# Two-layer graph attention: the turn of the probabilities and the O product two slots behind, part of the turns by VectorE blocks and a bounce through DRAM

## The edit

Item j's probabilities are now turned, and its O product made, in slot j+2 instead of j+1 (item 59 and those after it stay at j+1), and the residual follows one slot later than that; for this prob has two buffers, v and x_bias three. For 13 items (9, 13, ... 57, the second layer-1 item of each quad) the four TensorE transposes of prob are left out: DVE turns 32x32 blocks at the end of the item's own slot, SyncE (SP) writes them to DRAM and reads them back in four pieces, ACT makes the hi half and POOL the lo half from what was read. All 32 layer-0 results now take the way over blocks and DRAM, none the TensorE; six more buffers for them lie where the weights were. The order begins with 8 items of layer 0 and ends with 6 of layer 1 (6 and 4 before). The addition of the variance's constant moves from POOL to DVE, and two pairs of small DVE instructions (reciprocal, negative mean) become one each.

```diff
-    order = [(0, b) for b in range(6)] + [(1, 0), (1, 1)]
-    for b in range(6, graphs, 2):
-        order += [(0, b), (0, b + 1), (1, b - 4), (1, b - 3)]
-    return order + [(1, b) for b in range(graphs - 4, graphs)]
+    order = [(0, b) for b in range(8)] + [(1, 0), (1, 1)]
+    for b in range(8, graphs, 2):
+        order += [(0, b), (0, b + 1), (1, b - 6), (1, b - 5)]
+    return order + [(1, b) for b in range(graphs - 6, graphs)]
...
-    TURNED = range(4, B - 2)
-    IN_PLACE = range(6, 58)
-    UNTURNED = [k for k, (layer, b) in enumerate(ORDER) if layer == 1 and b not in TURNED]
+    IN_PLACE = range(0, 57)
+    EXTRA = 59
+    BY_BLOCKS = [k for k in range(8, 58) if k % 4 == 1]
+    TURNS = [sum(j not in BY_BLOCKS for j in range(k + 1)) for k in range(ITEMS)]
...
+    def turn_slot(j):
+
+        return j + 2 if j < EXTRA else j + 1
+
+    def y_slot(j):
+
+        return turn_slot(j) + 1
...
+    def normal_early(k):
+
+        return [it for it in at(lambda j: y_slot(j) + 1, k) if not prompt(it.n)]
...
+    def beta_slot(j):
+
+        return y_slot(j) + 1
+
+    def mid_blocks(k):
+
+        return [it for it in at(lambda j: beta_slot(j) + 1, k) if it.layer == 0]
+
+    def mid_read(k):
+
+        return [it for it in at(lambda j: max(beta_slot(j) + 1, POS[1, ORDER[j][1]] - 7), k) if it.layer == 0]
+
+    def by_blocks(it):
+
+        return it.n in BY_BLOCKS
+
+    def rank(it):
+
+        return BY_BLOCKS.index(it.n)
...
+        x_mid = [w_in[l, w] for l, w in [(0, w) for w in FACTORS] + [(1, "WqT"), (1, "WkT")]]
+        p_mid = [w_in[1, "WvT"], w_in[1, "Wo"]]
...
-        prob = sb("prob", [P, LC, L])
+        v_hi = [sb(f"v_hi{i}", [P, LC, D], F32R) for i in range(3)]
+        v_lo = [sb(f"v_lo{i}", [P, LC, D], F32R) for i in range(3)]
+        prob = [sb(f"prob{i}", [P, LC, L]) for i in range(2)]
...
+                if by_blocks(it):
+                    i, r = rank(it) % 2, rank(it)
+                    sp.wait_ge(p_blocks_done, r + 1)
+                    if r >= 2:
+                        sp.wait_ge(p_lo_done, r - 1)
+                    sp.dma_start(p_bounce_in[i], p_blocks[:]).then_inc(p_bounced[i], DMA)
+                    sp.wait_ge(p_bounced[i], (r // 2 + 1) * DMA)
+                    for b in range(QUADS):
+                        sp.dma_start(quads(p_mid[i])[b * QUAD:(b + 1) * QUAD], p_bounce_out[i][b]
+                                     ).then_inc(p_loaded[i], DMA)
...
+            def turn(it):
+
+                wait_items(pe, prob_done, it)
+                if it.n == EXTRA:
+                    wait_items(pe, h_lo_done, item(PAIRED.stop - 1))
+                elif it.n > 0:
+                    pe.wait_ge(pt_lo_done, TURNS[it.n] - 1)
+                transpose4(pt_bank(it), prob[it.n2]).then_inc(pt_psum, 1)
+
+            def o_bank_free(it):
+
+                if it.n == 1:
                     pe.wait_ge(w_lo_done, A_READY[1])
-                if n == UNTURNED[TURNED.start]:
-                    pe.wait_ge(centred_done, IN_PLACE.stop)
-                    pe.wait_ge(square_done, IN_PLACE.stop)
-                pe.wait_ge(mid_done, later.b + 1)
-                transpose4(ps_xt, x_mid[later.b4]).then_inc(xt_psum, 1)
+                if it.n - 2 in IN_PLACE:
+                    wait_items(pe, centred_done, it, lag=2)
+                    wait_items(pe, square_done, it, lag=2)
+                else:
+                    wait_items(pe, y_done, it, lag=2)
...
+                if by_blocks(it):
+                    pe.wait_ge(p_lo_done, rank(it) + 1)
+                else:
+                    pe.wait_ge(pt_lo_done, TURNS[it.n])
...
+            def average(it):
+
+                pt_ready(it)
+                wait_items(pe, v_lo_done, it)
+                o_bank_free(it)
+                product(o_bank(it.n), *pt_of(it), v_hi[it.n3], v_lo[it.n3]).then_inc(o_psum, 1)
...
-                it, before = item(k), item(k - 1)
+                it = item(k)
+                for old in turned(k):
+                    if k == old.n + 2 and not by_blocks(old):
+                        turn(old)
                 project_next(k)
                 if k == 1:
                     combine_weights(1, 0)
-                if before is not None:
-                    wait_items(pe, prob_done, before)
-                    transpose4(ps_pt, prob).then_inc(pt_psum, 1)
+                for old in turned(k):
+                    if k == old.n + 1 and old.n != EXTRA:
+                        turn(old)
...
-                for n in next_x(k):
-                    if n in UNTURNED:
-                        transpose_mid(item(n), n)
...
-                elif before is not None:
-                    wait_items(pe, pt_lo_done, before)
-                    wait_items(pe, v_lo_done, before)
...
+                for old in turned(k):
+                    if k == LAST:
+                        average_beside_last(old)
                     else:
-                        wait_items(pe, y_done, before, lag=1)
-                    product(o_bank(k - 1), pt_hi, pt_lo, v_hi[before.n2], v_lo[before.n2]).then_inc(o_psum, 1)
+                        average(old)
...
-                if it.layer == 1 and it.turned:
-                    act.wait_ge(turned_loaded[it.b2], it.due * QUADS)
+                if it.layer == 1:
...
+            def high_half_of_pt(it):
+
+                if by_blocks(it):
+                    act.wait_ge(p_loaded[rank(it) % 2], (rank(it) // 2 + 1) * DMA * QUADS)
+                    wait_items(act, o_psum, it, lag=1)
+                    nc.scalar.activation(by_block(pt_hi), of_blocks_2(p_mid[rank(it) % 2]),
+                                         ACT.Copy).then_inc(pt_hi_done, 1)
+                    return
+                act.wait_ge(pt_psum, TURNS[it.n])
+                nc.scalar.activation(pt_of(it)[0][:], pt_bank(it)[:], ACT.Copy).then_inc(pt_hi_done, 1)
...
                     if x_first(n, k):
                         high_half_of_x(item(n))
+                for old in turned(k):
+                    if k == old.n + 2 and not by_blocks(old):
+                        high_half_of_pt(old)
+                for old in normal_early(k):
+                    normalise(old)
+                for old in turned(k):
+                    if by_blocks(old):
+                        high_half_of_pt(old)
                 if next_h(k) is not None:
                     high_half_of_h(item(next_h(k)), next_h(k))
-                if before is not None:
-                    high_half(before, pt_psum, pt_hi[:], ps_pt[:], pt_hi_done)
-                if old is not None:
-
-                    wait_items(act, mean_done, old)
-                    square_rows(old, k - 2, 0)
-                    square_rows(old, k - 2, 1).then_inc(square_done, 1)
+                for old in turned(k):
+                    if k == old.n + 1 and old.n != EXTRA:
+                        high_half_of_pt(old)
+                for old in summed(k):
+                    square_of(old)
...
-                low_half(it, pt_hi_done, pt_lo[:], ps_pt[:], pt_hi[:], pt_lo_done)
+                hi, lo = pt_of(it)
+                low_half(it, pt_hi_done, lo[:], pt_bank(it)[:], hi[:], pt_lo_done)
+
+            def variance(it):
+
+                wait_items(dve, square_done, it)
+                nc.vector.tensor_scalar(var_eps[it.n2][:], square_sum[it.n2][:], D * EPS, None,
+                                        ALU.add).then_inc(var_done, 1)
...
+            def invert(it):
+
+                wait_items(dve, prob_done, it)
+                nc.vector.reciprocal(row_inv[it.n2][:], row_sum[it.n2][:]).then_inc(inv_done, 1)
...
-                mean_of(it, 0)
-                mean_of(it, 1).then_inc(mean_done, 1)
+                nc.vector.tensor_scalar(neg_mean[it.n2][:], y_sum[it.n2][:], -1.0 / D, None,
+                                        ALU.mult).then_inc(mean_done, 1)
...
-                it, before, old = (item(k + d) for d in (0, -1, -2))
-                if old is not None:
-                    residual(old, k - 2)
+                it = item(k)
+                for old in summed(k):
+                    residual(old, old.n)
+                if k > 0:
+                    invert(item(k - 1))
+                for old in turned(k):
+                    if k == old.n + 2 and not by_blocks(old):
+                        low_half_of_pt(old)
+                for mid in mid_blocks(k):
+                    blocks_of_mid(mid)
+                if it.layer == 0 and k > 0:
+                    make_mask(it)
...
-                if before is not None:
-                    low_half_of_pt(before)
-                if it.layer == 0 and k > 0 and not (k in PAIRED and k % 2 == 0):
-                    make_mask(it)
...
-                        low_half(later, xt_hi_done, xt_lo[later.n8][:], ps_xt[:], xt_hi[later.n8][:], xt_lo_done)
+                for old in turned(k):
+                    if k == old.n + 1 and old.n != EXTRA:
```

(133 more changed lines are left out.)

194 lines of the change are left out of this document (90 added, 104 removed).

## The computation

```python
def gnn(x, adj, Wq, Wk, Wv, Wo, bo, gamma, beta):
    Q, K, V = x @ Wq, x @ Wk, x @ Wv
    sc = einsum('bld,bmd->blm', Q, K) / sqrt(256)
    sc = where(adj == 0, -inf, sc)          # a row without edges: 0
    w = softmax(sc, axis=-1)
    y = x + einsum('blm,bmd->bld', w, V) @ Wo + bo
    return layer_norm(y, gamma, beta)       # over the 256 features
x = gnn(x, adj, layer 0 weights); x = gnn(x, adj, layer 1 weights)
```

## Where the time went without the edit

| what | value |
|---|---|
| median of 3 runs | 413.77 us (413.49 to 413.93) |
| profiled execution, its own time | 412.87 us |
| span of the profile | 410.8 us |
| PE busy | 401.0 us (98%) |
| PE weight loads (overlap PE) | 350.6 us (85%) |
| DVE busy | 344.7 us (84%) |
| ACT busy | 323.8 us (79%) |
| POOL busy | 295.5 us (72%) |
| DMA moved | 50.60 MB, mean 123 GB/s |
| mean granted TensorE clock | 0.998 of full speed |

### Profiler output for the unedited kernel

How to read it: one execution, slowest core, us unless ns; L and a number is a source line. 1 busy time by engine, 2 the same in 40 slices (tenths; PEclk the granted TensorE clock), 3 DMA queues, 4 the chain that set the end, 5 groups by cost and what they waited for, 6 DMA issues and landing times.

```text
span 410.8 us, 8250 instructions
## 1 busy us (share of the span) xinstructions
PE 401.0 (98%) x2330; PEld 350.6 (85%) x2330; DVE 344.7 (84%) x1166; ACT 323.8 (79%) x963; POOL 295.5 (72%) x319
## 2 busy tenths in 40 slices
PE   8999999999999999999999999999999999999992
PEld 7998988888888888888888888888888888889982
DVE  1478988988898898889889888888989888897987
ACT  3467878887897888888788888878888888787774
POOL 0636666687787868878786886878688687766654
PEclk9999999999999999999999999999999999999999
DMA  7974111623536053453615245261533612030012
GB/s 245 326 248 130 51 53 50 195 83 106 186 103 204 29 167 120 127 178 103 204 43 179 89 127 181 97 191 59 159 113 106 203 60 96 28 103 27 26 40 90
DMA packets 56652, 50.60 MB, mean 123 GB/s; under 512 B 4384, under 2 KB 53280, under 8 KB 56608
## 3 DMA queue, kind: packets, MB, share of 16 engines
q1 hardware_dynamic: 56608, 50.09, 38.8%
HBM read 34.87 MB, written 15.20 MB: 122 GB/s over the span
## 4 chain that ended last, share of the span: by engine, by line
PE 93%; DVE 3%; ACT 1%; issue 1%; POOL 0%; POOLq 0%; DVEq 0%
PE ps_sv L487 41%; PE ps_h L429 18%; PE ps_o L378 12%; PE ps_xt L378 9%; PE ps_pt L362 6%; PE ps_h L378 3%; DVE centred L724 1%; PE ps_xt L411 1%; PE ps_sv L460 1%; DVE y L761 1%; DVE v_lo L705 1%; ACT square L601 1%; PE ps_xt L362 1%; PE ps_sv L401 0%; PE ps_o L401 0%
## 5 line engine op out<-in xcount | busy, mean ns | idle before, releaser
L487 PE MATMUL ps_sv<-hc_hi,xt_lo 128*128 128x512 f32 x252 | 104.4, 414 | 0.0
L644 ACT ACTIVATE prob<-ps_sv,neg_max 128x256 f32<-128x256 f32 x128 | 60.8, 475 | 49.6 <-DVE neg_max L749 49.4
L487 PE MATMUL ps_sv<-hc_hi,xt_hi 128*128 128x512 f32 x252 | 98.8, 392 | 0.0
L487 PE MATMUL ps_sv<-hc_lo,xt_hi 128*128 128x512 f32 x252 | 98.2, 390 | 0.0
L909 POOL TENSOR_TENSOR x_out<-normal,beta 128x512 f32<-128x512 f32 x30 | 38.6, 1288 | 34.5 <-ACT normal L611 34.5
L611 ACT ACTIVATE normal<-centred,rstd 128x256 f32<-128x256 f32 x124 | 56.6, 507 | 3.7 <-issue 2.9
L487 PEld LDWEIGHTS ps_sv<-hc_hi,xt_hi 128*128 128x128 f32 x252 | 47.3, 188 | 10.9
L705 DVE TENSOR_TENSOR v_lo<-ps_sv,v_hi 128x512 fp32r<-128x512 f32 x64 | 44.2, 690 | 14.1 <-ACT v_hi L651 14.0
L487 PEld LDWEIGHTS ps_sv<-hc_lo,xt_hi 128*128 128x128 f32 x252 | 47.6, 189 | 8.1
L487 PEld LDWEIGHTS ps_sv<-hc_hi,xt_lo 128*128 128x128 f32 x252 | 47.4, 188 | 7.7
L749 DVE CUSTOM_DVE_ANT_0 ps_sv<-ps_sv,mask 128x256 f32<-128x256 f32 x128 | 53.1, 416 | 0.0
(11 more groups left out here) (137 smaller groups left out, 1161.4 us busy)
## 6 DMA issues: line engine op xcount, KB each, us to landing
xt_in<-in_x_t_dram SPq DMA_DIRECT2D x32, 256.0 KB, 3.0
adj_in<-in_adj_dram SPq DMA_DIRECT2D x32, 256.0 KB, 5.3
x_in<-in_x_dram SPq DMA_DIRECT2D x32, 256.0 KB, 5.1
out_dram<-x_out SPq DMA_DIRECT2D x30, 256.0 KB, 3.3
bounce<-blocks SPq DMA_DIRECT2D x26, 256.0 KB, 2.1
xt_mid<-bounce SPq DMA_DIRECT2D x104, 64.0 KB, 2.0
w_WqT<-in_L_WqT_dram SPq DMA_DIRECT2D x2, 256.0 KB, 4.4
w_WkT<-in_L_WkT_dram SPq DMA_DIRECT2D x2, 256.0 KB, 4.9
```

The lines of the kernel that those rows point to most:

```text
L487: last = nc.tensor.matmul(ps_sv[it.n2][:, c, :, :], u[:, f, rows], h_and_c(w, k, f), start=(i == 0), stop=(i == len(terms) - 1))
L644: last = nc.scalar.activation(prob[:, c, :], ps_sv[it.n2][:, c, 0, :], ACT.Exp, scale=-1.0, bias=neg_max[it.n2][:, c:c + 1], accum_out=row ...
```

## On the chip

Run time stayed within half a per cent, up by 0.36%.

| | before | after |
|---|---|---|
| median (lowest to highest) | 413.38 us (412.64 to 414.21, 12 runs) | 415.03 us (412.40 to 416.94, 12 runs) |
| ratio to before | | 1.0036, 95% interval 1.0019 to 1.0052 |
| profiled execution, span | 410.8 us | 412.4 us (its own time 414.5 us) |
| PE busy | 401.0 us | 394.8 us |
| DVE, ACT, POOL busy | 344.7, 323.8, 295.5 us | 358.0, 316.9, 308.4 us |

The change makes the kernel 0.4% slower, about 1.5 us; the forecast of 406.8 us lies 6.6 us under the kernel before as measured here. TensorE did lose work (busy 6.2 us less), but it stood idle for 17.6 us of the span (412.4 - 394.8) instead of 9.8.

The account below looks back on a forecast made before the run. TensorE was taken to set the time, busy for all 165.00 us between 200 and 365 us. 413.8 - 6.7 = 407.1, less a little behind each turn, plus some stalls, gave 406.8 us, range 404.8 to 411.5.

Parts of the forecast that it names:

- 19 turns that fall away: On TensorE: 13 turns of prob and 6 of a layer-0 result go, 19 x 0.35 = 6.7 us saved.
- some stalls: Unsized allowance for added waits in the sum, set against the little saved behind each turn, giving 406.8 us.
- a little more saved behind each turn: The matmul behind a turn is recorded longer too, so removing turns may save slightly more than 6.7 us; no size given.
- the bounce: Prob's way through DRAM: write 2.1 us, reading back like it, with one whole slot between blocks and O product.
- what a turn costs TensorE: One turn of four transposes holds TensorE 0.35 us; each instruction removed shortens the span by its own length.
- strongest other side: In 13 by-block slots POOL's 6.5 us exceeds 6.0; with late bounce TensorE loses 0.8 each, 10.4: 417.5 us; slower 0.09.
- VectorE's work, called a wash: DVE gains 19 block transposes of 0.70 us and loses 13 lo halves of prob, taken as balancing.
- the start, priced at up to 1 us: At the kernel's start the first layer-1 item now hangs on a bounce, costing up to 1 us.
- the tail keeps its shape: At the kernel's end, where TensorE works only 3.29 of 11 us, nothing was expected to change.
- the distance itself: Two slots instead of one between item and O product: said only to loosen the rest, with no size.

## Review

### Why the prediction was wrong

**The main cause.** The change moved waits onto TensorE that ate its saving. The forecast was 406.8 us, the result 415.03 against 413.38 before. The prediction's sum took 6.7 us off for 19 turns that fall away, and let "some stalls" be outweighed by a little more saved behind each turn; the stalls are the term that failed. By distances of starts in single traces TensorE was relieved of about 10.1 us (the 19 turns at 0.43 to 0.44 us, and 1.8 us that came with the two-slot distance), and about 11.7 us of waiting and half clock came in: 5.0 before slot 10, 3.5 between slots 10 and 57, 3.2 behind them.

Experiments show two parts of it. Six of the 13 items turned by blocks made TensorE wait for the bounce through DRAM: with the halves of prob taken from a constant tile, so that nobody waited for the bounce, while all the DMAs and all the work ran on, the kernel took 411.16 us, by ratios 4.1 less. The entry to the projections of two items at once (slots 7 and 8) cost TensorE waits of 0.9 and 2.47 us and then 3.4 us at half clock: with the order of three instructions changed there, the kernel took 413.71 us, by ratios 1.8 less. Both together took 409.35 us, 6.2 less. The last slots hold most of what is left, by the traces alone.

**Right: what a turn costs TensorE, and that it can be taken away.** The prediction priced a turn at 0.35 us. From scores to scores a slot without a turn and without a wait lasts 5.54 us, one with a turn 5.98: 0.44 us, 13 times 5.7 us. The six turns of layer-0 results were worth as much: with one of them two slots at the start lasted 6.48 and 6.49 us, without it 6.06 and 6.05. The difference to 0.35 is the first matmul behind the turn, which starts its successor 0.08 us late; the prediction had allowed for "a little" there.

**Wrong, the first of the stalls: the bounce.** The prediction put its write at 2.1 us, reading back "like it", and let one whole slot of 6.0 us between blocks and product stand for it. Measured from the end of the blocks to the last piece it took 5.4 to 8.0 us, where ScalarE asks for it after 7.0. The write landed in 2.0 to 3.5 us, as a rule near the price. Left out were SP's queue ahead of it (about 1.0 us as a rule, up to 2.5, behind other DMA issues), and that the four reads are issued one behind the other, 0.43 us each by the median, so that the last one lands over 3 us after the write. These usual steps make 6.4 us, so one slow step is enough: two items were late by SP's queue, two by a write that took 3.2 and 3.5 us to land, two by a last read that took 3.1 and 3.6 us. Why those landings were slow was not tried. Six bounces of 7.45 us and more were late, seven of 7.06 us and less were not: the slack was one of tenths, and the waits took 3.5 of the 5.3 us that the turns save between slots 10 and 57. The Trainium skill, page "DMA: Bandwidth & Descriptors", section "Latency and other measured facts", puts the fixed cost of a DMA at about 2 us, most of it the receipt from the target memory; the trace agrees with the 2 us, a 64 KB piece takes 2.0 us from issue to landing and the 256 KB write 2.2, and a bounce pays this twice in a row. What those 2 us are made of no run here shows.

**Its strongest other side named the right wait and the wrong reason.** It let TensorE wait in by-block slots because POOL has five operations of 1.29 us there, with a late bounce besides. POOL was the last releaser in the waits, but it had idled up to 1.1 us for ScalarE, and ScalarE for the DMA; with the bounce's wait taken away and POOL's work unchanged (230.7 us between slots 10 and 57, 229.8 in the kernel after), the waits were gone.

**Wrong without effect: VectorE's work, called a wash.** The prediction's own rows do not make it one: 19 block transposes of 0.70 us are 13.3 us, and the 13 lo halves of 0.68 us that go are 8.8. VectorE was busy 358.0 us after and 344.7 before. In the main stretch this cost nothing: with the bounce's wait gone TensorE had no idle time there, beside 257 us of VectorE's work in 276.

**Wrong: the start, priced at up to 1 us.** The prediction saw that the first layer-1 item now hangs on a bounce. Such a bounce, of the second layer-1 item, made the first wait: its slot lasted 6.98 us instead of 6.05. The prediction did not see that slot 7 now makes ready three x tiles, one of layer 1 whose lo half went from DVE to POOL, and that the new order puts a deviation behind these on POOL, the normalising behind the deviation on ScalarE, and the half of a projection that TensorE needs behind the normalising. With the bounce's wait for that item taken away a wait of 2.28 us stayed in slot 8; with the order changed it shrank to 1.16 us. The clock added to it: behind the 2.47 us wait it was granted at 0.50, 1.2 GHz, from 66.9 to 70.3 us, and matmuls of 512 columns started 0.43 us apart instead of 0.23. That is worth 1.4 us: the next seven distances between starts took 3.09 us, and 1.67 in the trace in which the clock stayed full. The three together make 4.8 us.

**Wrong: "the tail keeps its shape".** From slot 57 to the end the kernel after takes 52.4 us, before 48.7. About 1.8 us of that is no loss but the turn and O product owed from the start; on the other hand three turns fell away here, about 1.3 us, so that some 3.2 us are lost. Two waits that before did not have make half of it: 0.94 us for the lo half of item 59, which catches up from two slots to one, and 0.78 us for item 63's x. POOL's lo half of this x is the last releaser of the second wait, but POOL had itself idled 1.38 us for ScalarE's hi half, which stood behind four squares of two items:

```profile
388.27 0.62 ACT L692 ACTIVATE xt_hi<-xt_mid 128x512 fp32r<-128x512 f32 x1
388.97 1.51 POOL L1033 TENSOR_TENSOR xt_lo<-xt_mid,xt_hi 128x512 fp32r<-128x512 f32 x1 [1.38 <-ACT xt_hi L692]
389.63 0.28 PE L469 MATMUL ps_o<-v_hi,pt_hi 128*128 128x256 f32 x1
390.53 0.39 PE L469 MATMUL ps_h<-xt_hi,a_lo 128*128 128x256 f32 x1 [0.62 <-POOL xt_lo L1033]
```

The end behind the last O product is longer too. All this is read from the trace and was not tried.

**Wrong in the other direction: the distance itself.** With all probs turned by TensorE but two slots late, the stretch from slot 10 to 57 took 281.06 us, before 282.90, with the same number of turns: 5.98 us a slot instead of 6.02. The turn now stands ahead of the projection instead of the scores; that its neighbours are delayed less there is read from the two traces and was not tried alone. This gain was not in the sum.

### What to carry to other kernels

Work taken off a saturated engine pays only if what replaces it lands before that engine asks for it, so price the replacement as a chain (queue ahead of the issue, write, spaced reads, two landings, the two halves) and compare it with the slack, slot by slot, instead of comparing busy times. When a pipeline is deepened, look at its first and last slots by themselves: there several items are made ready at once, in-order engines put them in front of something urgent, and what was deferred is paid back. The last releaser in a list of waits may only be passing a wait on: follow it back until an engine had no idle time before it.

### What the runs showed of the hardware

TensorE's clock fell to 0.50 after a wait of 2.47 us in the kernel after and in the run with all turns by TensorE, after 2.48 us in the run without the wait for prob's bounce, and after 2.29 us where item 9 had a constant tile besides. It stayed full behind a wait of 2.28 us when item 9 alone took a constant tile, and behind 1.16 and 1.01 us in the two runs with the changed order. Each of these is one trace; with waits of 2.3 us both outcomes were seen. Over the 12 runs of the kernel after the mean granted clock was 0.989 in the slowest (416.94 us) and 0.996 in the fastest (412.40 us). It does not explain every spread: with item 9 on the constant tile a run of 411.75 us had 0.990 and one of 415.32 us had 0.990 too. The Trainium skill, page "TensorE: Matmul & The Clock Gate", section "What's actually happening", says that the engine's clock is gated to half when it has been idle; the traces with the fall agree (0.50 for 3.4 us).

The first matmul behind a turn starts its successor about 0.08 us late (0.31 us instead of 0.23). The group of score matmuls that stands behind the turn had a mean of 415 ns between slots 10 and 57 before, and 389 ns once the turn stood ahead of the projection; there the projection's first group went from 398 to 433 ns, with all probs turned by TensorE.

A bounce of 256 KB through DRAM, one write and four reads of 64 KB from one queue, took 5.4 to 8.0 us from the end of the blocks, though each of its DMAs by itself landed in about 2 us by the median. In the two runs in which only the start was made faster, the waits for the bounces of items 9 and 13 grew: 0.50 and 0.46 us in the kernel after, 0.86 and 1.51 with item 9's x from a constant tile, 1.29 and 0.84 with the changed order. SP issued item 9's write 1.03 us after the blocks in the kernel after and 2.59 us after them in these two.
